# First attention: weight sums by TensorE, two absolute sums on ScalarE, int8 steps and additions at other places

**Profile.** How to read it: one execution, slowest core, us unless ns; L and a number is a source line. 1 busy time by engine, 2 the same in 40 slices (tenths; PEclk the granted TensorE clock), 3 DMA queues, 4 the chain that set the end, 5 groups by cost and what they waited for, 6 DMA issues and landing times.

```text
span 497.4 us, 8896 instructions
## 1 busy us (share of the span) xinstructions
PE 482.1 (97%) x2998; PEld 429.8 (86%) x2998; DVE 384.2 (77%) x979; ACT 297.7 (60%) x701; POOL 277.5 (56%) x370
## 2 busy tenths in 40 slices
PE   9999999999999999999999999999999999999983
PEld 7788888999888888889999999999999989899972
DVE  2767876785766498988888788888888895667897
ACT  2366246337555667756776676776775766655663
POOL 1344344224575556487786686776786796422344
PEclk9999999999999999999999999999999999999997
DMA  9912000020131103765656656655656656000002
GB/s 283 363 44 86 0 1 1 0 76 11 53 98 51 35 0 92 211 183 157 199 159 168 186 149 172 184 159 164 190 148 174 183 149 161 1 1 0 2 1 84
DMA packets 55628, 54.47 MB, mean 110 GB/s; under 512 B 3744, under 2 KB 50464, under 8 KB 55584
## 3 DMA queue, kind: packets, MB, share of 16 engines
q1 hardware_dynamic: 54496, 52.86, 36.6%
q10 hardware_dynamic: 1088, 1.05, 0.6%
HBM read 34.37 MB, written 19.53 MB: 108 GB/s over the span
## 4 chain that ended last, share of the span: by engine, by line
PE 70%; DVE 11%; DMA 6%; ACT 4%; POOL 3%; issue 3%; SPq 1%; ACTq 0%; DVEq 0%; POOLq 0%
PE bank L452 18%; PE bank L453 18%; PE bank L454 18%; PE bank L751 3%; PE bank L753 3%; PE bank L752 3%; DMA MV<-turned_dram 2%; DMA turned_dram<-BT 2%; PE bank L685 2%; PE bank L684 2%; PE bank L765 1%; ACT E L969 1%; PE bank L697 1%; PE bank L695 1%; PE bank L581 1%
## 5 line engine op out<-in xcount | busy, mean ns | idle before, releaser
L1278 POOL TENSOR_TENSOR PT_lo<-MV,PT_hi 128x512 fp32r<-128x512 f32 (+1 forms) x96 | 84.9, 920 | 49.7 <-ACT PT_hi L1072 49.7
L1061 ACT ACTIVATE PR<-SM,nmax 128x128 f32<-128x128 f32 (+3 forms) x128 | 72.0, 562 | 56.6 <-DVE nmax L1648 55.3
L1220 POOL TENSOR_TENSOR E_lo<-E,E_hi 128x512 fp32r<-128x512 f32 x24 | 31.0, 1297 | 54.5 <-ACT E_hi L974 46.8
L1648 DVE CUSTOM_DVE_ANT_0 SM<-bank,causal 128x384 f32<-128x384 f32 (+3 forms) x102 | 54.0, 530 | 7.9 <-PE bank L753 6.3
L452 PE MATMUL bank<-XT_hi,W_hi 128*128 128x512 f32 x128 | 52.5, 410 | 0.3 <-DVE XT_lo L1366 0.2
L454 PE MATMUL bank<-XT_hi,W_lo 128*128 128x512 f32 x128 | 50.5, 394 | 0.0
L453 PE MATMUL bank<-XT_lo,W_hi 128*128 128x512 f32 x128 | 50.4, 394 | 0.0
L1667 DVE STREAM_TRANSPOSE BT<-PR 128x128 f32<-128x128 f32 (+1 forms) x100 | 46.1, 491 | 3.5 <-POOL PR L1262 2.3
L1072 ACT CAST PT_hi<-MV 128x512 fp32r<-128x512 f32 (+1 forms) x100 | 40.5, 454 | 13.8 <-DMA MV<-turned_dram 13.6
L969 ACT ACTIVATE E<-bank,nmax 128x512 f32<-128x512 f32 x24 | 16.5, 688 | 41.8 <-DVE nmax L1436 41.7
L454 PE MATMUL bank<-PT_hi,V_lo 128*128 128x128 f32 (+3 forms) x130 | 41.5, 319 | 0.0
(11 more groups left out here) (197 smaller groups left out, 1605.7 us busy)
## 6 DMA issues: line engine op xcount, KB each, us to landing
MV<-turned_dram SPq DMA_DIRECT2D x100, 160.0 KB, 3.2
turned_dram<-BT SPq DMA_DIRECT2D x25, 384.0 KB, 2.9
stage<-pack SPq DMA_DIRECT2D x32, 256.0 KB, 3.8
turned_dram<-BT SPq DMA_DIRECT2D x25, 256.0 KB, 3.3
ln_dram<-Wq_sb SPq DMA_DIRECT2D x4, 512.0 KB, 2.6
Wk_sb<-ln_dram SPq DMA_DIRECT2D x16, 128.0 KB, 2.9
X<-x SPq DMA_DIRECT2D x2, 512.0 KB, 8.5
wraw<-wupT SPq DMA_DIRECT2D x1, 1024.0 KB, 10.4
```

Of the source, the lines that this page charges most:

```text
L1061: act.activation(PR[:, c, 0:(c + 1) * P], SM[:, c % 2, 0:(c + 1) * P], ACT.Exp, bias=nmax1[:, c:c + 1], scale=-1.0, accum_out=sum1[:, c:c ...
L1220: pool.tensor_tensor(E0_lo[:, m, :], E0[:, m, :], E0_hi[:, m, :], ALU.subtract).then_inc(e0_lo, 1)
L1278: pool.tensor_tensor(by_quad(PT_lo[w % 2], c), moved_part(w, c), by_quad(PT_hi[w % 2], c), ALU.subtract).then_inc(mv_lo, 1)
L1648: dve.tensor_tensor_reduce(SM[:, c % 2, 0:n], s_bank(w, c)[:, 0:n], mask, 1.0, HIGHEST, ALU.add, ALU.min, nmax1[:, c:c + 1]).then_inc(s_ma ...
```

**Old kernel.**

| | us |
|---|---|
| median of three runs | 502.12 (500.81 to 502.67) |
| profiled execution, its own time | 499.2 |
| span of the profile | 497.4 |
| TensorE matmul busy | 482.1 (97%) |
| VectorE busy | 384.2 (77%) |
| ScalarE busy | 297.7 (60%) |
| GpSimd busy | 277.5 (56%) |

**Task.**

```python
# layer 1: attention with 3 heads, softmax over the query axis
Q = einsum('bne,hde->hbnd', x, Wq)   # K and V likewise
w = softmax(einsum('hbnd,hbmd->hbnm', Q, K) / sqrt(256), axis=2)
out = mean(einsum('hbnm,hbmd->hbnd', w, V), axis=0) @ fc_w.T + fc_b
# layer 2: each of W_up, W_gate, W_down becomes ternary
scale = mean(abs(w)) + 1e-8
q = clip(round(w / scale), -1, 1) * scale
# layer 4: int8 weights, one scale for each output row
w_scale = max(abs(weight), axis=1) / 127
w_q = clip(round(weight / w_scale), -128, 127)
```

**Change tried.** The sum over partitions of the three columns of absolute sums is a matmul with a tile of ones, written to a score bank that step 2 uses for its third tile, in place of a GpSimd reduction over partitions. ScalarE makes two of the three sums of absolute weights after step 0, VectorE the third. The int8 steps 0 and 1, before between the maxima of step 1, stand behind that step, with the scales between them. The additions of the first half to X, before ahead of step 3, stand in pairs behind its first two maxima.

```diff
@@ tiles
-        w_sum = sb("w_sum", [P, 3])
@@ TensorE
+        W_SUM_BANK = (2 * CT + 2) % 3
             def scores0(s, m):
...
+                if (s, m) == (2, 2):
+                    pe.wait_ge(t_step, 1)
...
+            def weight_sums():
+                pe.wait_ge(t_abs, 3)
+                pe.matmul(bank[W_SUM_BANK][:, 0:3], ones[:], w_abs[:], start=True, stop=True).then_inc(t_sum, 1)
...
                 attend0(s)
+                if s == 1:
+                    weight_sums()
@@ ScalarE
+            def ternary_abs(i):
+                act.wait_ge(ld_w[i], 16)
+                scratch = tneg[:] if i == 0 else T_gate[:].rearrange("p k e -> p (k e)")
+                act.activation(scratch, wraw[:, i, :], ACT.Abs, accum_out=w_abs[:, i:i + 1]).then_inc(t_abs, 1)
...
                     y_hi(s + 1)
+                if s == 0:
+                    ternary_abs(0)
+                    ternary_abs(2)
@@ GpSimd
                 if s == 1:
                     add_bias(1, fcb_bc)
-                    pool.wait_ge(t_abs, 3)
-                    nc.gpsimd.partition_all_reduce(w_sum[:], w_abs[:], P, RADD).then_inc(t_sum, 1)
@@ VectorE
             def ternary_scales():
                 dve.wait_ge(t_sum, 1)
-                dve.tensor_scalar(tscale[:], w_sum[:], 1.0 / (DE * D), 1e-8, ALU.mult, ALU.add).then_inc(t_step, 1)
+                dve.tensor_scalar(tscale[:], bank[W_SUM_BANK][:, 0:3], 1.0 / (DE * D), 1e-8, ALU.mult, ALU.add).then_inc(t_step, 1)
...
+            def add_rows(b, c0, c1):
+                dve.wait_ge(o0_psum, b + 1)
+                dve.wait_ge(x_biased, CT * (b + 1))
+                for c in range(c0, c1):
+                    t = CT * b + c
+                    dve.tensor_tensor(X[:, t, :], bank[6 + c // 2][:, (c % 2) * D:(c % 2 + 1) * D], X[:, t, :],
+                                      ALU.add).then_inc(x_added, 1)
...
             def weights_between(s):
                 if s == 0:
-                    ternary_abs(0)
+                    ternary_abs(1)
                 elif s == 1:
-                    ternary_abs(1)
-                    ternary_abs(2)
+                    int8_weights(0)
+                    ternary_scales()
+                    int8_weights(1)
                     int8_weights(2)
                     int8_weights(3)
                 elif s == 2:
-                    ternary_scales()
                     ternary(0, T_up2)
...
                     max0(s, m)
-                    if s == 1 and m in (1, 2):
-                        int8_weights(m - 1)
+                    if s == H0 and m < 2:
+                        add_rows(0, 2 * m, 2 * m + 2)
...
                     if s == H0 + 1 and m == 0:
+                        dve.wait_ge(x_added, CT)
                         ln_statistics(2)
...
                 weights_between(s)
-                if s == H0 - 1:
-                    dve.wait_ge(o0_psum, 1)
-                    add_half(0, 0)
```

More of the change, by code:

```diff
@@ L21 @@
 AX = mybir.AxisListType
-RADD = bass.bass_isa.ReduceOp.add
 P = 128
```

**Estimate beforehand.** TensorE was taken as the limit, with only about 1.24 us idle plus slow restarts recoverable from 30 to 123 us. 502.1 - 0.5 - 0.2 - 0.4 + 0.2 gave 501.2 us, 8 times in 10 between 499.5 and 502.6.

**Outcome.** Faster: a run takes 0.58% less time than it did.

The changed kernel takes 498.38 us (median of 21 runs, 496.76 to 501.35), the kernel before 501.05 us beside it (median of 21, 498.78 to 504.81). The ratio is 0.9942 with a 95% interval of 0.9925 to 0.9958: 2.9 us faster (2.1 to 3.8); the two medians differ by 2.7 us. The profiled executions differ by less (spans 497.4 and 496.3 us), because the one of before, at 499.2 us, was quick beside its 21 runs. So the two traces are compared by stretch, not by span.

A forecast was written before the change was run, and what follows sets the result against it.

The forecast's parts named there:

- the cap: TensorE from 30 to 123 us: at most about 1.24 us of idle time, plus a few tenths from slow restarts, returns.
- The mechanism of the other cause: Heads 1 to 3: earlier first maxima on VectorE close TensorE's holes; 0.5, 0.2 and 0.4 us, less 0.2.
- head 2, from its first maximum: Head 2's largest TensorE hole: first maximum near 59.1 us in place of 59.61, half a microsecond sooner.
- the added matmul: The sum on TensorE after head 1: takes back 0.2 us, an estimate.
- head 1, the diagonals gone: Head 1 loses its diagonal tiles on VectorE, worth another 0.2 us.
- head 3, the additions split: Head 3 no longer waits for 1.41 us of additions ahead of its first maximum, worth some 0.4 us.
- The scales, diagonals and last steps: VectorE before head 2's first maximum: under 1 us for scales, 0.8 for diagonals, 1.5 for the last two int8 steps.
- GpSimd's idleness: Near 56 us GpSimd has nothing to do; diagonals, 1.52 us before, estimated at 0.8, scales under 1 us.
- The rival that was priced: Head 2: scales and diagonals keep durations, first maximum 1.8 us later, total 503.5 us; slower by over 0.5%: 0.06.
- The base: Time of the kernel before from which the terms were subtracted: 502.1 us.

**Why the prediction was wrong.**

Predicted were 501.2 us and no change beyond half a per cent; measured were 498.38 us, outside the range of 499.5 to 502.6, and 2.9 us (2.1 to 3.8) less than before. The step that failed is the cap: the prediction took TensorE's own work as fixed, so that only its idle time could come back, and put nothing for the tiles that move when one is dropped. The mechanism of the other cause it had right, but sized at 0.9 us net; the trace shows 1.3 us of it, and the time 2.0 (1.0 to 3.1).

**The main cause is the order of the work in the first attention; the second is the addresses.** With the old addresses put back, the changed kernel was still 2.0 us faster than before (1.0 to 3.1), and the trace shows 1.3 us of that as holes of TensorE that closed, as heads 1 to 3 together took 26.00 us in place of 27.30. The second cause is that dropping the 12-byte tile w_sum moved all tiles behind it down by 32 bytes: the kernel before with that tile allocated last, and nothing else changed, was 0.9 us faster (-0.2 to 1.9), and over three pairs of kernels that differ only in this the mean gain is 1.2 us (an estimate, about 0.4 to 2.0). In the traces the mean step (start to next start) of the 256-column matmuls of W and XT is 115.4 to 116.4 ns in the three kernels at the new addresses and 118.4 to 118.7 in the four at the old ones. The prediction did not speak of the deleted tile at all.

**The cap.** It said that at most 1.24 us of idle time, and a few tenths lost in slow restarts, could come back between 30 and 123 us, as TensorE was busy for 91.76 of 93.00 us there. For the holes this held: 1.3 us came back. It was wrong as a cap on the kernel, because a busy engine can also get quicker: TensorE's busy time in the whole span fell from 482.1 to 479.6 us.

**The terms of the sum.** Lengths of a head are from its first score to the next projection; measured is the changed kernel.

| term | predicted | measured |
|---|---|---|
| head 2, from its first maximum | 0.5, less 0.2 for the added matmul | 0.82 with the matmul (9.78 to 8.96) |
| head 1, the diagonals gone | 0.2 | 0.30 (8.79 to 8.49) |
| head 3, the additions split | 0.4 | 0.24 (8.73 to 8.49), but not by the split |
| moved tiles | not seen | about 1.2 |

Head 2 was mis-sized by its durations. The scales, diagonals and last steps were put at 3.3 us from the sum to the first maximum (under 1, 0.8 and 1.5); they took 2.6 us (55.27 to 57.85), 0.75, 0.38 and 1.45 of them. Counted from TensorE's first instruction of head 2, the first maximum came after 2.89 us in place of 3.70. That GpSimd's idleness would shorten the scales and diagonals was right: the diagonals took 0.46 us in place of 1.52, the half scale 0.17 in place of 1.22. With the GpSimd reduction kept, and its subtractions late beside the scales, two scales took 1.21 and 1.32 us, and each ended 0.03 us behind one of GpSimd's subtractions. The Trainium skill, SBUF — State Buffer, section "SBUF: two separate sides", says that VectorE in its two-port modes and GpSimd lock one shared pair of ports for a whole instruction, and the other waits; these rows agree.

Head 3's gain was credited to the wrong part. With the additions back in one block ahead of head 3, and the weight sums as in the change, head 3 took 8.51 us, as with the additions in pairs at the same addresses. Its first maximum had been late because the scales stood in front of it, beside GpSimd's subtractions, and only just: in the kernel before with the tile moved these subtractions began at 66.30 us in place of 66.60, the half scale ended at 71.38 in place of 71.67, the first maximum began at 76.63 in place of 76.93, and head 3 took 8.49 us in the same order. Likewise the int8 steps behind head 1 only move time: 0.25 us won in head 1, 0.20 lost in head 2. The weight sums alone (two on ScalarE, the sum on TensorE, the scales behind it) make the whole gain of the order that the traces show: heads 1 to 3 took 26.05 us with them, 26.00 with all parts at the same addresses, 27.30 before.

**The rival that was priced** (the scales and diagonals keep their long durations and push the first maximum to 61.4 us) did not happen, for the reason above.

**The GpSimd reduction** was taken to be worth nothing, as TensorE never waited for it before. That is right only for direct waits in the kernel before. With ScalarE's two sums alone and the reduction kept, GpSimd began its next subtraction at 65.89 us, TensorE lost 0.37 us in front of head 2's attention and head 3 grew from 8.73 to 9.24 us; of the 1.27 us that head 2 had won (9.78 to 8.51) only 0.38 was left from head 1's scores to the feed-forward part. By time that kernel was 1.9 us faster than before (0.5 to 3.3), so the loss is shown in its trace and not at the end.

**The base.** The forecast of 501.2 us started from the 502.12 us of three runs; over 21 runs the kernel before has a median of 501.05. That is 1.1 us of the distance in microseconds and does not touch the ratio.

What stays open: by what rule the address sets a matmul's step; with 64 bytes in the place of the dropped tile the matmuls of W, GF and T_down went back to their old steps but those of T_up did not. Also open is how much of the address's gain comes by the steps. In the traces TensorE waits 2.0 to 2.1 us for VectorE near 213 us in three kernels that have a tile in w_sum's place and TensorE's sum, and 0.9 to 1.1 us in the other five. And it is open why the whole change at the old addresses gains 2.0 us by time (1.0 to 3.1) and the weight sums alone 0.7 (-0.6 to 1.9), while their stretches agree within 0.1 us; the intervals overlap.

**What to carry to other kernels.**

A tile that is added, dropped or resized can move every tile behind it, as here; where TensorE sets the pace, compare the starts of successive matmuls before and after, and test the move alone by allocating the tile elsewhere. A cap taken from idle time holds for holes only. When one engine's late work is taken away, ask which engine is next in line: here TensorE had not waited for GpSimd's reduction before, and with VectorE quicker it lost 0.37 us behind it, and 0.51 us in head 3, until the reduction moved as well.

**What the runs showed of the hardware.**

- Identical matmuls of 256 columns take 113 to 114 or about 118 ns a step, and a shift of their tiles by 32 bytes moved the mean of a kind by 1 to 2.5% for four of five kinds (W and XT: 118.4 to 118.7 ns against 115.4 to 116.4), and the fifth hardly.
- These steps were read at the full clock: in both kernels TensorE's granted clock was 1.00 (2.4 GHz) from 25 to 489 us. In two other traces, both with a tile in w_sum's place, it was half of that (1.2 GHz) for 3.41 us near 215 us, from 0.7 to 1.0 us behind the end of a wait of TensorE of 2.1 and 2.0 us; a third kernel had a wait of 2.1 us there and no such stretch. The blocks of W and XT shown lie behind it.
- The same block of 48 attention matmuls on the same tiles takes 5.46 us in one head and 5.65 in the next, in one execution, with no waits in it. The cause is open.
- VectorE's scales of 128x3 elements took 0.17 us with GpSimd idle and up to 1.32 us beside its subtractions; those of 1.2 us and more ended 0.03 us behind one of them each time.
- A reduction over partitions on GpSimd shows as 0.43 to 0.57 us, yet its next work starts only 7.2 to 7.9 us after the row began (three traces), though the inputs of that work were there 4.6 to 6.6 us earlier; the same sum as a matmul with ones holds TensorE for 0.14 us. The Trainium skill, GPSIMD Engine Reference, section "4. When to use GPSIMD", calls GpSimd the only option for a cross-partition reduce; the measurement differs, and for a plain sum TensorE was the cheaper one.
